# Two attention layers: score products of two heads on the two row halves of TensorE, six single PSUM banks, another order in each slot

**Trace summary.** How to read it: one execution, slowest core, us unless ns; L and a number is a source line. 1 busy time by engine, 2 the same in 40 slices (tenths; PEclk the granted TensorE clock), 3 DMA queues, 4 the chain that set the end, 5 groups by cost and what they waited for, 6 DMA issues and landing times. The chain is left out here.

```text
span 6502.7 us, 116141 instructions
## 1 busy us (share of the span) xinstructions
PE 4777.8 (73%) x40092; PEld 2867.1 (44%) x40313; DVE 4184.9 (64%) x9235; ACT 2331.6 (36%) x4415; POOL 1750.0 (27%) x2105
## 2 busy tenths in 40 slices
PE   3699999967673066476576647999966599977998
PEld 2233333333342055444333434444434377755776
DVE  7566666568897811288798965555569655476554
ACT  2365556630142010344101114555531144422444
POOL 2443343210143300033103433433324311054110
PEclk8899999988886555766687769999987699988999
DMA  1212112000033142510000002222200000000000
GB/s 38 46 37 42 32 39 40 17 5 0 16 119 104 32 116 66 112 39 29 9 0 0 0 16 48 51 49 49 43 1 0 18 1 0 1 1 1 1 0 26
DMA packets 230199, 202.44 MB, mean 31 GB/s; under 512 B 23553, under 2 KB 203867, under 8 KB 229339
## 3 DMA queue, kind: packets, MB, share of 16 engines
q1 hardware_dynamic: 229787, 196.88, 12.8%
HBM read 118.68 MB, written 72.88 MB: 29 GB/s over the span
## 5 line engine op out<-in xcount | busy, mean ns | idle before, releaser
L542 DVE TENSOR_REDUCE rotary_maxima<-rotary_ps_s 128x2 f32<-128x1024 f32 x512 | 616.9, 1221 | 414.5 <-PE rotary_ps_s L716 412.9
L765 ACT ACTIVATE rotary_probs<-rotary_ps_s 128x512 f32<-128x512 f32 x1024 | 556.1, 596 | 386.1 <-PE rotary_ps_s L732 371.3
L542 DVE TENSOR_REDUCE alibi_maxima<-alibi_ps_s 128x2 f32<-128x256 f32 (+3 forms) x512 | 412.8, 822 | 372.3 <-PE alibi_ps_s L719 368.9
L2052 DVE SCALAR_TENSOR_TENSOR x<-moe_ps_out,moe_weights,x 128x128 f32 (+1 forms) x1024 | 285.7, 344 | 457.7 <-PE moe_ps_out L2093 429.9
L2093 PEld LDWEIGHTS moe_ps_out<-w_moe_w,moe_hidden 128*128 128x128 f32 x4096 | 495.0, 192 | 108.3 <-issue 80.7
L765 ACT ACTIVATE alibi_probs<-alibi_ps_s 128x512 f32<-128x512 f32 (+3 forms) x1024 | 402.6, 440 | 339.6 <-PE alibi_ps_s L735 334.6
L2093 PE MATMUL moe_ps_out<-w_moe_w,moe_hidden 128*128 128x128 f32 x4096 | 500.6, 275 | 0.0
L2080 PE MATMUL moe_ps_hidden<-moe_z,w_moe_w 128*128 128x512 f32 x1024 | 488.4, 599 | 0.0
L2142 ACT ACTIVATE moe_hidden<-moe_ps_hidden,w_moe_b 128x512 f32<-128x512 f32 x512 | 345.8, 688 | 359.6 <-PE moe_ps_hidden L2080 348.0
L932 PE MATMUL moe_ps_experts<-w_moe_w,moe_normedT 128*128 128x512 f32 x512 | 307.7, 754 | 124.8 <-DVE moe_others L900 124.8
L732 PE MATMUL rotary_ps_s<-rotary_q_stack,rotary_k_stack 128*128 128x512 bf16 x1017 | 339.3, 392 | 30.7 <-ACT rotary_probs L765 7.3
(11 more groups left out here) (457 smaller groups left out, 10543.7 us busy)
## 6 DMA issues: line engine op xcount, KB each, us to landing
rotary_parts<-rotary_part SPq DMA_DIRECT2D x96, 128.0 KB, 2.2
rotary_q_stack<-rotary_parts SPq DMA_DIRECT2D x192, 64.0 KB
rotary_k_stack<-rotary_parts SPq DMA_DIRECT2D x192, 64.0 KB
convolve_bands<-in_filters SPq DMA_DIRECT2D x192, 64.0 KB, 2.7
alibi_parts<-alibi_part SPq DMA_DIRECT2D x96, 128.0 KB, 2.2
alibi_q_stack<-alibi_parts SPq DMA_DIRECT2D x192, 64.0 KB
alibi_k_stack<-alibi_parts SPq DMA_DIRECT2D x192, 64.0 KB
delta_n<-convolved SPq DMA_DIRECT2D x16, 256.0 KB, 2.0
```

What stands on the lines that cost most here:

```text
L542: v.tensor_reduce(maxima[:, blk, 2 * pair:2 * pair + 2], ps_s1[t % 2][:, :, 0:keys_of(blk)], AXIS.X, ALU.max).then_inc(s.max_made, 1)
L765: nc.scalar.activation(probs[u % 8][:, 0:T - lo], ps_s2[m][:, 0:T - lo], ACT.Exp).then_inc(s.exp_made, 1)
L2052: v.scalar_tensor_tensor(xb, ps_out[e % 2][:, b:b + 1, :], weights[par][:, b, e:e + 1], xb, ALU.mult, ALU.add).then_inc(s.added, 1)
```

**Timings so far.**

| | us |
|---|---|
| median of three runs | 6523.39 |
| profiled execution, device time | 6504.49 |
| its span, first to last instruction | 6502.7 |
| rotary attention (130 to 1332) | 1202 |
| ALiBi attention (3837 to 4776) | 939 |

**Reference program.**

```python
# rotary (sublayer 1)
q, k = apply_rope(q), apply_rope(k)
w = jax.nn.softmax(jnp.einsum('bhqd,bhkd->bhqk', q, k * scale), axis=-1)
o = jnp.einsum('bhqk,bhkd->bhqd', w, v);  return o @ w_out + b_out
# ALiBi (sublayer 7)
scores = einsum('bhqd,bhkd->bhqk', q, k) / sqrt(HD) - m * rel
scores = where(tril, scores, -inf);  o = softmax(scores) @ v;  return o @ Wo.T
```

**Patch.**

- Score products contract over 64 rows: the even head of a pair uses partitions 0 to 63, the odd one 64 to 127, of one q tile per pair (q stack and its constant rows halve). The causal masks stay whole 128-row products and stand behind both products of a pair.
- `ps_s1` and `ps_s2` are three single banks each, used in turn by product u = 2t + head. VectorE reduces one head at a time; product u waits for reduce (exponential) u-3.
- In each slot PE does s1 and masks, s2 and masks, pv, and then the slot's job. Jobs move to odd slots: projections to 1, 3, 5, 9, 11, 19 (1, 3, 5, 19), quads to 7, 15, 21, 27, `oT` 13, maxima 17, output 23. The normalisation of the next sequence moves from slot 1 to slot 31 of the round before, its statistics from 28 to 16.
- All 19 rounds are written out.
- Biases of the rotary layer become one three-row bf16 product over all 512 columns ahead of the block's products; `BiasRows.cut` prepares them once.
- At the start VectorE fills only q stack 0, ahead of its memsets; ScalarE fills k stack 0, and stacks 1 and 2 at the ends of rounds 0 and 1. In the causal layer SyncE also loads three swapped constants that nothing reads.

```diff
-    qs = [ph.sb(f"q_stack{j}", [P, HEADS, T], BF16) for j in range(3)]
+    qs = [ph.sb(f"q_stack{j}", [P, PAIRS, T], BF16) for j in range(3)]
-    ps_s1 = [ph.ps(f"s1_{j}", [P, 2, T]) for j in range(2)]
-    ps_s2 = [ph.ps(f"s2_{j}", [P, T]) for j in range(2)]
+    ps_s1 = [ph.ps(f"s1_{j}", [P, T]) for j in range(3)]
+    ps_s2 = [ph.ps(f"s2_{j}", [P, T]) for j in range(3)]
...
-                        dve.wait_ge(s.s1_done, 32 * b + t + 1)
-                        v.tensor_reduce(maxima[:, blk, 2 * pair:2 * pair + 2], ps_s1[t % 2][:, :, 0:keys_of(blk)],
-                                        AXIS.X, ALU.max).then_inc(s.max_made, 1)
+                        for two in range(2):
+                            u = 2 * t + two
+                            dve.wait_ge(s.s1_done, 64 * b + u + 1)
+                            v.tensor_reduce(maxima[:, blk, 2 * pair + two:2 * pair + two + 1], ps_s1[(j - 1 + u) % 3][:, 0:keys_of(blk)],
+                                            AXIS.X, ALU.max).then_inc(s.max_made, 1)
...
+                        for two in range(2):
+                            u = 2 * t + two
+                            rows = slice(two * ROWS, (two + 1) * ROWS)
+                            at_least(pe, s.max_made, 64 * b + u - 2)
+                            last = mm(ps_s1[(jb + u) % 3][:, 0:n], qs[jb][rows, pair, blk * P:(blk + 1) * P],
+                                      ks[jb][rows, pair, 0:n], start=True, stop=not causal)
+                            if not causal:
+                                last.then_inc(s.s1_done, 1)
+                        if causal:
+                            for two in range(2):
+                                last = mm(ps_s1[(jb + 2 * t + two) % 3][:, n - P:n], w.ident16, w.later_keys, start=False, stop=True)
+                                last.then_inc(s.s1_done, 1)
...
+                        mm(bank[:], k.ones3[:], bias.rows[:, 0:C].unsqueeze(1).broadcast_to([3, BLK, C]), start=True, stop=False)
                     for b in range(BLK):
-                        last = mm(blocks(b), nT[:, b * P:(b + 1) * P], w.wv, start=True, stop=not rope)
-                        if rope:
-                            last = mm(blocks(b), k.ones_row[:], w.rows[:, 0:C], start=False, stop=True)
+                        last = mm(blocks(b), nT[:, b * P:(b + 1) * P], w.wv, start=not rope, stop=not rope or b == BLK - 1)
...
+                if isinstance(r, int) and r < 2:
+                    fill(qs[r + 1], q_rows[:].unsqueeze(2))
+                    fill(ks[r + 1], probs[7][:].unsqueeze(1))
```

More of the change, by code:

```diff
@@ L371, in leave, with rounds @@
         self.before = (read, value)
[L374 to L390, removed]
+def rounds(eng, seqs, run):
+    for r in range(seqs + 3):
         run(r, r % 3)
@@ L448, in attention @@
     LOADS = 2 * 2 * 6 + 2
+    CONSTANTS = 2 + (6 if causal else 0)
+    if causal:
+        swapped = [ph.sb(f"swapped{n}", [P, P], BF16) for n in range(3)]
+        straight = (w.ident16, w.later_keys, w.later_keysT)
+        masks = (straight, swapped)
     with nc.Block() as block:
@@ L557, in _ @@
             norm.dve_statistics(dve, 0, 0)
+            dve.wait_ge(s.stack_loaded, 16 * CONSTANTS)
+            v.tensor_copy(qs[0][:], q_rows[:].unsqueeze(2).broadcast_to([P, PAIRS, T])).then_inc(s.q_set, 1)
+            norm.dve_normalise(dve, 0, 0)
+            for j in range(3):
+                v.memset(va[j][:, :, :, HD:], 0.0).then_inc(s.v_padded, 1)
+            v.memset(zeros[:], 0.0).then_inc(s.v_padded, 1)
+            dve.wait_ge(s.v_padded, 4)
+            for j in range(3):
+                v.memset(va[j][:, :, :, HD:HD + 1], 1.0).then_inc(s.v_padded, 1)
+            if rope:
+                bias.cut(k, dve, w.rows[:], s.bias_steps, s.bias_cut)
             rounds(dve, seqs, run)
@@ new lines, in run @@
+                    if on[2]:
+                        if t % 16 == 0:
+                            pe.wait_ge(shift_loaded[t // 16], 32 * (c + 1))
+                        qd, kb = t // 8, t % 8 // 2
+                        pair = 2 * qd + t % 2
+                        lo = first_of(kb)
+                        for m in range(2):
+                            u = 2 * t + m
+                            rows = slice(m * ROWS, (m + 1) * ROWS)
+                            at_least(pe, s.exp_made, 64 * c + u - 2)
+                            last = mm(ps_s2[(jc + u) % 3][:, 0:T - lo], ks[jc][rows, pair, kb * P:(kb + 1) * P], qs[jc][rows, pair, lo:T],
+                                      start=True, stop=not causal)
+                            if not causal:
+                                last.then_inc(s.s2_done, 1)
+                        if causal:
+                            for m in range(2):
+                                last = mm(ps_s2[(jc + 2 * t + m) % 3][:, 0:P], w.ident16, w.later_keysT, start=False, stop=True)
+                                last.then_inc(s.s2_done, 1)
@@ L692, in run @@
                         turns.leave(s.oT_read, d + 1)
-                    if t == 23 and on[3]:
+                    if t == OUT_SLOT and on[3]:
                         turns.take(pe)
+                        if rope:
+                            mm(bank[:], k.ones3[:], bias.rows[:, C:2 * C].unsqueeze(1).broadcast_to([3, BLK, C]), start=True, stop=False)
                         for n in range(BLK):
-                            last = mm(blocks(n), oT[:, n * P:(n + 1) * P], w.wo, start=True, stop=not rope)
-                            if rope:
-                                last = mm(blocks(n), k.ones_row[:], w.rows[:, C:2 * C], start=False, stop=True)
+                            last = mm(blocks(n), oT[:, n * P:(n + 1) * P], w.wo, start=not rope, stop=not rope or n == BLK - 1)
                         last.then_inc(s.out_written, 1)
@@ L803, in read_maxima, with fill @@
                 nc.scalar.mul(shift[:], bank[0:PAIRS, :], -1.0).then_inc(s.mT_read, 1)
-            act.wait_ge(s.v_padded, 7)
+            def fill(stack, row):
+                nc.scalar.copy(stack[:], row.broadcast_to(list(stack.shape))).then_inc(s.stack_set, 1)
+            act.wait_ge(s.stack_loaded, 16 * CONSTANTS)
+            fill(ks[0], probs[7][:].unsqueeze(1))
             rounds(act, seqs, run)
@@ L2448, in load_weights @@
         a0.wo = load("att0_wo", [C, C], io["att0_wo"])[:]
-        a0.rows = load("att0_rows", [1, 2 * C], io["att0_rows"])
+        a0.rows = load("att0_rows", [3, 2 * C], io["att0_rows"])
         bias = load("att0_bias", [C, 4], io["att0_bias"])
```

120 lines of the change are left out of this document (51 added, 69 removed).

**Outcome.** Change in run time: -5.3%.

The changed kernel takes 6175.41 us (median of four runs, 6170.18 to 6180.19), 0.9469 of the kernel before [0.9453, 0.9486], against a forecast of 6190 in 6090 to 6400. Its profiled execution has a span of 6168.4 us, 334 under the one before; the forecast's sum was -333. The sum is right, and its terms are not all: rotary gave 297 where 268 were forecast, ALiBi 44 where 65 were. The other stages together took 7 us more in this execution; no stage of theirs is edited in any run of this study, and they vary between 4361 and 4380 us from trace to trace, so the 7 are no gain or loss of the change. The median lies 15 us under the forecast because the forecast carried the 0.29% between median and profiled execution over, and after the change it is 0.08%.

The account below looks back on a forecast made before the run. PE's in-order stream, with stalls of a two-deep buffer, was taken to bound the kernel. Rotary -268 and ALiBi -65 gave -333 of 6504.49, so 6171, or 6190 with the median's 0.29%; range 6090 to 6400, 8 in 10.

Parts of the forecast that it names:

- 268 were forecast: Rotary's total gain in us: start -24, rounds -233, end -12, and +1 for round 1 of one-head reduces.
- 65 were: ALiBi's total gain in us: start -21, first full round -8, fourteen rounds -33, end -3.
- by-hand step: Two slots of a rotary round after the change: 2.7 us, 2.75 with pv's wait, 44 for 16.
- 7.5: Rotary round: us that jobs in odd slots, normalisation and round's end add by overrunning 0.7 us of free PE time.
- 1 us for ACT's copies: Rotary round: 1 us added because ACT's copies delay exponentials, giving 52.5 a round against 68.2.
- for a pair I take 0.22: Score pairs on opposite row halves run together at 0.22 us: -13.4 us of PE work a rotary round, -8.5 in ALiBi.
- The 0.28: Score pair time if the skill page's 3.07 is read as 77% of ideal; total some 85 us higher, near 6275.
- 0.12 was taken: Cost in us of one change of tile shape on PE; 112 more changes an ALiBi round give +13.4.
- 35.5 forecast: Rotary's stack chain by POOL and SP: us from the start of rotating q to the load of the shift.
- the next round can start at 48, just under 52.5: Rotary's stack chain: q ready about 10 us into a round, 2 to land; covered unless the round is shorter than 49.
- Rival 5: TensorE's clock falls because PE is less busy; 2% chance; against it, 0.89 clock with PE busy 29 of 44 us.
- +5 forecast: Rotary's first full round: ACT's 7 us of fills at the end of round 1 delay the first exponentials, +5 us.

Follow-up runs that it names:

- the shorter reduce: Changed kernel with rotary's VectorE reduces reading 256 of the 512 keys: 6148.83 us in one run.
- the later pv: Changed kernel with pv moved from even slots to the odd slot behind them, jobs to the next even ones: 6172.30 us in one run.
- half masks: Changed kernel with each 128-row ALiBi mask product made two 64-row products on the half of its head: 6100.76 us, 0.9364 of the kernel before.
- the extra products: Changed kernel with four unread 128-row products behind each s1 pair in round 1, plus 64-row masks, early fills and earlier shift store: 6073.16 us, 0.931.

**Why the prediction was right, and where it was not.**

**The loop.** The by-hand step "1.54 + 1.15 = 2.7, and pv waits about 0.1 for its last exponential: 2.75" holds to two hundredths: 2.70 with the exponentials' loop taken away, 2.77 with it. If the 2.70 is the loop of reduces, it also tells why neither the shorter reduce nor the later pv alone gives much.

**The jobs.** "7.5" and "1 us for ACT's copies" are the terms that failed in rotary's rounds, 52.5 against 49.8. Slot pairs of the round at 591 sum to 49.8, sixteen of 2.77 to 44.3: the jobs cost 5.4. Slot pair by slot pair: four projections 1.5 (1.2 forecast), v 0.7 (0.6), out 0.8 (1.0), statistics with the maxima 1.2 (1.2), the round's end 1.2 (1.5), quads 0.0 (2.0), copies 0.0 (1.0). A quad is 0.59 of TensorE, and the slot pairs with one take 2.77 or 2.78 like the plain ones: its work on both engines falls into waits.

**The pairs.** "Between 0.215 ... and 0.43 ... for a pair I take 0.22": 0.22. The 0.28 worked out from the Trainium skill, "TensorE: Matmul & The Clock Gate", section "Measured speedup vs the span model", is not what two row halves show here.

**The change of shape.** 0.12 was taken, 0.11 measured; ALiBi's rounds came to 49.9 for 50. The half masks show that the 112 changes had a price in the round, 5.0 of it, and the products over 128 rows that the pairs in ALiBi, with whole masks, cost 2.3 a round more than they gave. The Trainium skill, "TensorEngine Tiling (Array Packing)", section "Key Properties", calls for a drain at a change of mode; the trace agrees, with 0.11.

**The queues.** 36.4 us from the rotation of q (600.63) to the shift's load (637.04), 35.5 forecast; "the next round can start at 48, just under 52.5". With rounds of 49.8 that margin shrank to at most 2 us, and when a transfer is late the round is.

**The clock.** This step failed. Rival 5 asked whether TensorE's clock falls "because PE is less busy" and answered from its busy time. In the score rounds TensorE is busy for more of the time than before, and the clock still does not rise. What changed it there is that the score products use 64 rows: with 128 rows rotary's score round has 0.80 and is back at 43.3, and with one half alone all of rotary's full rounds run at 0.50. Rotary's +7 is this price. Of ALiBi's +14, 8 go with 128 rows, and 9 with half masks and the extra products; the other 5 stay with a clock of 0.95, so they have another cause, which no run isolates (VectorE is busy for 30.4 us of that round, 26.7 before: its reduces are one head each now, a term that the forecast priced in rotary alone). That the missed loss and the overestimated jobs, +20 and -35, cancel in part is chance, and so is it that the 7 us of the other stages bring the span to the forecast's 334.

**The fills.** +5 forecast for rotary's first full round, in ALiBi not priced: 5.7 and 7.1 came off these rounds when the fills were moved.

**What to carry to other kernels.**

When products are packed on row halves, keep everything around them in the same shape, masks included: each change of shape cost 0.11 here, as much as two 128-column products, and a round without them was 5.0 shorter. Look at the granted clock of each stage, not at TensorE's busy time, above all where half of the rows work alone. And when a hand-drawn loop has the length that the trace shows, look for a second loop of that length before spending work on the first.

**What was not expected of the hardware.**

TensorE at 0.50 granted clock with 99.81 us busy of 100 (64-row products one at a time on one half, with 128-row products between them), through all of rotary's full rounds, and 1.00 in the same rounds when the two products of a pair run together on opposite halves; pairs without pv, in the score rounds, stayed at 0.50 all the same. In ALiBi, with whole-row masks among such products, it moved between 0.50 and 1.00. And two 64-row products together cost 0.22 from start to start, what one product over 128 rows cost before (0.215).
